# The first late expert of level 1 is prepared ahead of the tiles instead of inside them

### Which function is being tuned?

```python
x = x + gnn(layernorm(x), adj, W, b)            # dis * adj * dis @ x @ W.T + b

def moe_level(x, Wr, W1, b1, W2, b2, k=2):
    probs = softmax(x @ Wr)
    _, top_idx = top_k(probs, k)
    dispatch = one_hot(top_idx, E).sum(axis=-2)
    xm = x[:, :, None, :] * dispatch[..., None]
    h = relu(einsum("bsed,edf->bsef", xm, W1) + b1)     # 256 -> 1024
    y = einsum("bsef,efd->bsed", h, W2) + b2            # 1024 -> 256
    return sum(y * probs[..., None], axis=2)

h0 = moe_level(layernorm(x), Wr0, W1_0, b1_0, W2_0, b2_0)   # 4 experts
x = x + moe_level(h0, Wr1, W1_1, b1_1, W2_1, b2_1)          # 8 experts
```

### What was edited?

Expert 5 of level 1 leaves the turns. Its two loads are issued when the last correction of the middle groups is made; ScalarE squares them when the last combined rows are made, ahead of its pad rows; TensorE sums after the count; VectorE makes the scales after the table, and the low halves after the parameters of now six experts; ScalarE rounds the high halves after the pad rows. The tile steps 0 to 3 keep experts 6 and 7 as turns. The waits on weights and parameters follow.

```diff
--- before.py
+++ after.py
@@ -46,6 +46,7 @@
     ATB = 2 * NB * P
     EARLY = EM - 3
     FULL = 2 * T // TP
+    LATE = EARLY + 1
     EPS_LN, EPS_DEG = 1e-5, 1e-8
     Wr, W1, b1, W2, b2 = (Wr0, Wr1), (W1_0, W1_1), (b1_0, b1_1), (W2_0, W2_1), (b2_0, b2_1)
     W1v = [w.rearrange("e (k p) f -> e p k f", p=P) for w in W1]
@@ -774,7 +775,7 @@
 
 
             NT = TILES[l]
-            first, last = (EARLY, EM) if l else (0, EARLY)
+            first, last = (LATE, EM) if l else (0, EARLY)
             at_first = 0 if l else 2
             t_end = at_first + 2 * (last - first)
             peeled = EXPERTS[l] + 2
@@ -888,6 +889,7 @@
             tiles(0)
             load_results(0)
             sp.wait_ge(corr_made, NB)
+            w_load(sp, *turn_tiles(EARLY))
             tiles(1)
 
             for h in range(2):
@@ -995,10 +997,10 @@
 
                 def step(t, h, turn, ended):
                     if l == 1:
-                        if turn and h and turn[0] > EARLY:
-                            pool.wait_ge(params_made, 2 + turn[0] - EARLY)
-                        elif not turn:
-                            pool.wait_ge(params_made, 2 + EM - EARLY)
+                        if turn and h and turn[0] > LATE:
+                            pool.wait_ge(params_made, 2 + turn[0] - LATE)
+                        elif not turn and h:
+                            pool.wait_ge(params_made, 2 + EM - LATE)
                     if not (isinstance(t, int) and t == TILES[l] - 1):
                         keep(l, t + 1, 1 - h)
                     if not (isinstance(t, int) and t == 0):
@@ -1128,7 +1130,10 @@
             tiles(0)
             results_done(0)
             in_groups(act, group_mid, NG)
+            act.wait_ge(xr_made, 2 * NB)
+            w_square(act, *turn_tiles(EARLY))
             pads(act, 1, range(1, EXPERTS[1], 2))
+            w_high(act, *turn_tiles(EARLY))
             tiles(1)
             results_done(1)
             for c in range(0, NB, 2):
@@ -1343,7 +1348,9 @@
 
             in_groups(dve, group_mid, NG)
             table_dve(dve, 1)
-            level_params_dve(dve, 1, 0, EARLY)
+            w_scale(dve, "tiles", *turn_tiles(EARLY))
+            level_params_dve(dve, 1, 0, LATE)
+            w_low(dve, *turn_tiles(EARLY))
             dve.wait_ge(corr_made, NB)
             dve.memset(CB[:, :], 0.0)
             dve.drain()
@@ -1548,7 +1555,7 @@
 
                     if l == 0 and isinstance(t, int) and t == 1:
                         pe.wait_ge(w_lo, 2 * EXPERTS[0])
-                    if l == 1 and h and turn and turn[0] > EARLY:
+                    if l == 1 and h and turn and turn[0] > LATE:
                         pe.wait_ge(w_lo, 2 * (EXPERTS[0] + turn[0]))
                     if l == 1 and h and not turn:
                         pe.wait_ge(w_lo, 2 * (EXPERTS[0] + EM))
@@ -1581,6 +1588,8 @@
             peaks_pe(pe, 2, 2)
             in_groups(pe, group_mid, NG)
             count(1)
+            pe.wait_ge(xr_copied, 2 * NB)
+            w_sum(pe, "tiles", *turn_tiles(EARLY))
             tiles(1)
             transpose_coefficients(1)
 
```

### Where does the old version spend its time?

The page is one execution under the profiler, slowest core; times in us unless marked ns, Lnnn a source line. Parts: engine busy times, 40 slices in busy tenths (PEclk is TensorE's granted clock), DMA queues, the critical chain, the costliest instruction groups (busy, mean ns, idle before and its releaser), DMA issues. The chain is left out here.

```text
span 808.5 us, 19709 instructions
## 1 busy us (share of the span) xinstructions
PE 654.1 (81%) x5550; PEld 547.8 (68%) x5551; DVE 479.8 (59%) x1327; ACT 415.8 (51%) x724; POOL 274.0 (34%) x431
## 2 busy tenths in 40 slices
PE   5667599889428899999999598158889999999941
PEld 3555498768317788888888354137678888888830
DVE  4788846566673777775554378726754444444418
ACT  6789613343416988885443032138855544555500
POOL 5566323456551132332222025702332222222220
PEclk9899899889659999999999668568999999999975
DMA  8776052463434465542220512444522222211436
GB/s 285 226 252 242 19 171 92 125 190 130 140 111 133 113 149 139 156 105 54 53 53 25 210 43 79 143 141 131 134 52 47 48 48 52 52 43 48 144 112 228
DMA packets 97802, 95.30 MB, mean 118 GB/s; under 512 B 59137, under 2 KB 83394, under 8 KB 95490
## 3 DMA queue, kind: packets, MB, share of 16 engines
q1 hardware_dynamic: 87922, 71.25, 31.4%
q0 software_dynamic: 7392, 20.23, 7.4%
q10 hardware_dynamic: 2416, 2.91, 1.2%
HBM read 58.66 MB, written 27.31 MB: 106 GB/s over the span
## 5 line engine op out<-in xcount | busy, mean ns | idle before, releaser
L1104 ACT ACTIVATE U<-Z,tprm 128x256 f32<-128x256 f32 (+1 forms) x352 | 167.9, 528 | 178.1 <-PE Z L1514 103.0
L1512 PE MATMUL Z<-xT,R 128*128 128x256 f16 (+1 forms) x704 | 182.8, 263 | 14.1 <-issue 9.2
L1514 PE MATMUL Z<-xT,R 128*128 128x256 f16 (+1 forms) x704 | 182.9, 263 | 0.0
L1513 PE MATMUL Z<-xT,R 128*128 128x256 f16 (+1 forms) x704 | 182.1, 262 | 0.0
L1296 DVE TENSOR_TENSOR rows<-U 128x512 f16<-128x512 f32 (+1 forms) x176 | 108.8, 618 | 111.9 <-ACT U L1110 108.9
L986 POOL DMA_INDIRECT ys<-yout,yid x76 | 73.9, 972 | 292.6 <-DVE yout L1270 266.1
L1526 PE MATMUL Y<-R,U 128*128 x608 | 167.3, 275 | 2.4 <-DVE yout L1270 2.3
L1527 PE MATMUL Y<-R,U 128*128 x608 | 167.2, 275 | 0.0
L1528 PE MATMUL Y<-R,rows 128*128 x608 | 167.0, 275 | 0.0
L1512 PEld LDWEIGHTS Z<-xT,R 128*128 x704 | 71.4, 101 | 30.1 <-issue 20.7
L1431 PE MATMUL Y<-U,R 128*128 128x256 f16 x256 | 74.1, 289 | 3.8 <-DVE U L1212 3.8
(11 more groups left out here) (258 smaller groups left out, 1054.7 us busy)
## 6 DMA issues: line engine op xcount, KB each, us to landing
stage<-in_L_ffn_W_dram SPq DMA_DIRECT2D x24, 1024.0 KB, 5.5
stage<-in_adj_dram SPq DMA_DIRECT2D x8, 1024.0 KB, 6.2
U<-in_adj_dram SPq DMA_DIRECT2D x8, 1024.0 KB, 5.4
R<-ys SPq DMA_DIRECT2D x16, 512.0 KB, 7.4
yout<-in_x_dram SPq DMA_DIRECT2D x18, 128.0 KB, 2.1
x_dram<-yout SPq DMA_DIRECT2D x16, 128.0 KB, 3.1
pad_rows<-zeros SPq DMA_DIRECT2D x8, 256.0 KB, 5.2
R<-x_dram SPq DMA_DIRECT2D x1, 2048.0 KB, 10.3
```

The costliest lines, as they stand in the source:

```text
L1104: act.activation(hid[:, c, 0:w], Z[:, c, 0:w], ACT.Relu, bias=tprm[:, h, 2 + c:3 + c], scale=tprm[:, h, 0:1]).then_inc(hid_made, 1)
L1512: pe.matmul(z, hi, xT[:, h, k, wide], start=(k == 0), stop=False)
L1513: pe.matmul(z, hi, xT[:, h, KD + k, wide], start=False, stop=False)
L1514: ins = pe.matmul(z, lo, xT[:, h, k, wide], start=False, stop=(k == KD - 1))
```

### How fast was the old version?

| what | before |
|---|---|
| median of 3 runs | 810.75 us (810.18 to 811.63) |
| profiled execution, its own time | 810.29 us |
| its span | 808.5 us |
| PE busy | 654.1 us (81%) |
| DVE busy | 479.8 us (59%) |
| ACT busy | 415.8 us (51%) |
| POOL busy | 274.0 us (34%) |
| high half of a weight, L369 ACT, x24 | 47.8 us, 1997 ns each |
| low half of a weight, L376 DVE, x24 | 56.3 us, 2350 ns each |
| load of a weight to `stage`, x24 | 1024.0 KB, 5.5 us to landing |

### What did the forecast say?

Scatters were taken to bound the kernel before level 1's tiles, weight preparation its first steps. Two 8.7 us steps made plain were taken to give 3.3 us, added work costing nothing: 807.4 us, between 804.6 and 809.6.

### Did it help?

The kernel needs nearly the same time, 0.39% less.

The changed kernel takes 809.27 us (median of 20 runs, 807.14 to 812.13) where the kernel before takes 812.02 us on the same chips (20 runs). The ratio is 0.9961, 95% interval 0.9951 to 0.9971: faster by 0.39%, or 3.2 us (0.0039 x 812), between 2.4 and 4.0 us.

The account below looks back on a forecast made before the run.

Parts of the forecast that it names:

- What bounds the stretch ahead of the tiles: Before level 1's tiles: the scatters bound the start, first matmul at 533.08; added preparation stays off the path, little to spare.
- How long the six steps are: Level 1's six tile steps with weight preparation: from 533.08 to about 585.3, 8.7 us each.
- Why they are long: Inside these steps: squares, high halves (2.0 us) and low halves (2.35 us) come between activations and subtractions TensorE needs.
- What a freed step takes: Two steps become plain: at 7.9 us each 1.6 us is gained, at 6.6 or 7 us 3.5 to 4.2; 3.3 taken.
- The way to slower that was named: Before the tiles: loads or squares slip, low halves end 5 us late, clock stays low, 812.8 us; slower 0.08.

### Why was the prediction right in its time, and what it had wrong?

**The outcome.** 3.3 us less was forecast, for two steps of the tile loop freed of weight work; 3.2 us less was measured (ratio 0.9961, interval 0.9951 to 0.9971). The main cause is a wait that goes with each late expert, one whose weights are prepared inside the tile steps of level 1 (counted from 0; experts 5, 6 and 7 before the change, 6 and 7 after it). At the head of the odd step behind an expert's preparation, ahead of that step's first matmul, TensorE waits for the low half of the expert's W2 (each weight is split into a high and a low half), and the matmul comes another 1.5 to 1.7 us after VectorE has made that half. With three late experts the kernel before has three long steps (2, 4 and 6: 9.76, 9.48 and 9.83 us), with two the changed one has two (9.58 and 9.75 us); step 6 fell to 7.91 us, which is 1.9 of the 2.5 us gained in steps 0 to 7. Moving these waits alone, with all weight work left in the steps, took the kernel before from 812.83 to 808.35 us, ratio 0.9941 (0.9927 to 0.9954), 4.8 us by the ratio against the 3.2 us of the change. Step 6 then took 8.04 us, 1.8 us less; with step 5, into which up to 0.7 us of it moved, 1.1 us less. So by these single traces the wait is between 1.1 and 1.8 us of the 1.9. What is left of them, a clock that fell to 0.83 in step 6 of the kernel before and 0.49 us for which TensorE waited there for the last weight's square, was not measured by itself.

**What bounds the stretch ahead of the tiles: right.** The scatters were said to set the start of the tiles, and the preparation put there to stay off the path with little to spare. From the last scatter's start to the first matmul it is 7.66 us, before 8.15 us. The second low half of the expert prepared there ends 0.5 us after the first matmul; the first subtraction comes 2.1 us later and is released by ScalarE. (It was taken to be wanted 2 us after the first matmul; it came 2.9 us after it in the kernel before, 2.6 us in the changed one.) With the whole preparation of this expert left out the kernel took 811.05 us against 812.83 us, ratio 0.9979 (0.9968 to 0.9991), no faster than the change, so the work ahead costs nothing.

**How long the six steps are: right on average.** 8.7 us each was read from the chain for steps 0 to 5; from first matmul to first matmul they take 52.6 us, 8.8 each. From step 2 on they alternate, about 9.6 and 8.0 us, which the average hid, and with it the cause. The sum also stopped short of step 6, in which the last weight is finished: it took 9.83 us, and it is the step that gained most.

**Why they are long: wrong.** The reason given was that squares, high halves and low halves come between the activations and subtractions that TensorE needs. With the waits moved in the changed kernel, steps 3 and 4, with weight work, take 7.92 and 8.06 us and steps 5 to 7, without, take 7.75, 7.91 and 7.87 us: that work costs 0 to 0.3 us there. In step 2 it may cost 0.6 to 0.8 us (8.51 us; TensorE waits 0.39 us of it for a square). So the reason given was a part of the cause and not its bulk. The wait was to be read in the code (`pe.wait_ge(w_lo, ...)` under `h`) and in the trace, where TensorE is idle 2.25 and 2.18 us at the heads of steps 3 and 5 and 0.30 and 0.46 us at those of steps 4 and 6; at that of step 7 it is idle only 1.12 us, but starts 1.53 us after the low half's end, as at the other two.

**What a freed step takes: the mis-sized term.** About 7.05 us was assumed, because the one plain step measured 7.9 us and 1 us of it was idle. The plain steps of the changed kernel take 7.75, 7.91 and 7.86 us, and that idle time is part of each. By the plain step as it stood (7.9 us) and the average of 8.7 us the sum would have been 1.6 us. The steps really gave 2.5 us in the traces (70.31 to 67.77 us), since the step that became short had taken 9.8 and not 8.7 us. The two errors, a plain step too short and an average in place of the long step, worked against each other; that 3.3 us stands so close to the measured 3.2 us is luck.

**What stays open.** 2.5 us of a measured 2.4 to 4.0 us is in these steps of the two traces, so nothing more has to be explained. A gain of up to 1 us ahead of the tiles could not be settled: the kernel without this preparation stands at 0.9979 (0.9968 to 0.9991), the one with its loads alone at 0.997 (0.9955 to 0.9984). Nor could the share of the wait in the whole time: with the waits moved in both kernels, the change is still worth about 2.1 us (0.9941 to 0.9915, intervals that overlap), of which the traces show 1.0 us as a wait for a tile's rows that came up only with the moved waits.

**The way to slower that was named** was low halves that end 5 us after the first matmul. They ended 0.5 us after it.

### What carries over to other kernels?

Before weight work inside a loop is moved out, look at single steps, not their average: alternating lengths point to a wait that stands in every second step. Ask what the wait guards and when that is first used; here the low halves awaited at the heads of steps 3, 5 and 7 are first used in steps 6, 7 and 8, and moving the waits added no work and gave at least as much (0.9941, 0.9927 to 0.9954) as moving the work (0.9961, 0.9951 to 0.9971). Both together gave 0.9915.

### What did the runs show of the hardware?

- A late wait at TensorE costs more than the lateness: the matmul came 1.61 and 1.69 us after the low half's end in the changed kernel, and 1.53, 1.54 and 1.53 us after it in the kernel before. In the code the registers with the weights' addresses are loaded behind the wait; how much of the 1.6 us is theirs was not measured by itself. With the waits moved, and long fulfilled, the heads of steps 3 to 8 of the changed kernel had 0.92 to 1.05 us idle.
- A fall of TensorE's clock need not lengthen a step. Behind idle times of 2.06 and 2.31 us the granted clock of steps 3 and 5 of the changed kernel was 0.78 (1.2 GHz for part of the step, 2.4 GHz for the rest), and TensorE was busy 7.60 and 7.20 us; with the waits moved it was 1.00, and TensorE was busy 6.96 and 6.83 us. The steps took 7.92 and 7.75 us either way, the busy time filling what was idle.
- While VectorE made the low halves (530.91 to 535.53), a GpSimd copy of one element per partition took 2.25 us, where the same copy takes 0.18 us at 536.12, and ended with them, at 535.58. The Trainium skill's page "SBUF — State Buffer", section "Who interferes with whom", says that VectorE and GpSimd share a port pair as an exclusive lock, so that the second to issue is blocked until the first has finished, and that a VectorE instruction with two SBUF inputs, which a low half is, contends so with a GpSimd instruction that reads SBUF. The trace agrees. It cost nothing here, since ScalarE's first activation was released by TensorE at 536.15, but only 0.5 us were left.
- A tile's rows that are loaded behind a weight of 1024 KB on the same queue can arrive late: with the waits moved in the kernel before, a half tile's load issued at 580.84, 1.8 us behind the weight's, let TensorE start only at 588.10, after 1.80 us idle for these rows. In the changed kernel the first tile's load, with no weight just ahead, was issued at 531.99 and TensorE started at 534.99. No run moved this load alone.
